# A mixture-of-experts stage that takes its 64 experts in an order worked out on the chip

**Trace summary.** How to read it: one execution, slowest core, us unless ns; L and a number is a source line. 1 busy time by engine, 2 the same in 40 slices (tenths; PEclk the granted TensorE clock), 3 DMA queues, 4 the chain that set the end, 5 groups by cost and what they waited for, 6 DMA issues and landing times.

```text
span 4402.0 us, 64806 instructions
## 1 busy us (share of the span) xinstructions
PE 3999.5 (91%) x19065; PEld 3138.5 (71%) x19066; DVE 2605.4 (59%) x3914; ACT 1797.8 (41%) x2835; POOL 648.8 (15%) x1116
## 2 busy tenths in 40 slices
PE   3888889597994899999999999999999999999999
PEld 2566668454442788878777888787878778777777
DVE  4455556623466575576566654767665656777774
ACT  3211111111101464465455553656554545566663
POOL 0000000000000222222222221222221112222221
PEclk7988889798997999999999999999999999999999
DMA  2000000100312686686686765878775767888884
GB/s 76 27 13 17 20 20 22 44 0 0 118 59 74 212 279 216 210 294 222 220 273 214 236 221 173 291 252 282 223 256 173 243 210 243 273 299 286 278 277 126
DMA packets 216506, 767.41 MB, mean 174 GB/s; under 512 B 23657, under 2 KB 27105, under 8 KB 216297
## 3 DMA queue, kind: packets, MB, share of 16 engines
q1 hardware_dynamic: 183894, 648.15, 41.5%
q0 software_dynamic: 32544, 118.38, 11.6%
HBM read 699.05 MB, written 67.39 MB: 174 GB/s over the span
## 4 chain that ended last, share of the span: by engine, by line
issue 36%; DMA 21%; POOL 6%; POOLq 5%
DMA out<-late,idx 21%; POOL late L1614 3%; POOLq L1613 2%; POOL meta L1606 2%; POOL meta L1608 1%; POOLq L1609 1%; POOLq L1634 1%; POOLq L1605 1%; POOLq L1603 1%; POOL meta L1602 0%; POOLq L1627 0%; POOLq L1632 0%; POOLq L1637 0%; POOLq L1630 0%; POOLq L1638 0%
## 5 line engine op out<-in xcount | busy, mean ns | idle before, releaser
L1376 PE MATMUL ps<-whi,xT 128*128 128x512 f32 x5136 | 1632.3, 393 | 2.1 <-DVE xT L1532 2.1
L1516 DVE TENSOR_TENSOR wlo<-late,whi 128x1024 fp32r<-128x1024 f32 x1152 | 1346.3, 1221 | 200.1 <-ACT whi L1440 196.3
L1440 ACT ACTIVATE whi<-late 128x1024 fp32r<-128x1024 f32 x1152 | 1156.2, 1061 | 148.1 <-DMA late<-in_weights 145.3
L1376 PEld LDWEIGHTS ps<-whi,xT 128*128 128x128 f32 x5136 | 967.6, 188 | 203.1 <-issue 2.5
L1376 PE MATMUL ps<-wlo,xT 128*128 128x512 f32 x2568 | 1002.4, 390 | 0.0
L1395 PE MATMUL ps<-whi,hxT 128*128 128x512 f32 x2568 | 695.2, 400 | 0.0
L1376 PEld LDWEIGHTS ps<-wlo,xT 128*128 128x128 f32 x2568 | 484.0, 188 | 97.5
L1540 DVE TENSOR_TENSOR late<-ps,late 128x256 f32<-128x256 f32 x321 | 134.7, 422 | 689.4 <-ACT late L1454 627.5
L1395 PEld LDWEIGHTS ps<-whi,hxT 128*128 128x128 f32 x2568 | 469.9, 190 | 88.0
L1454 ACT ACTIVATE late<-ps 128x256 f32<-128x256 f32 x321 | 122.5, 382 | 655.7 <-PE ps L1376 600.4
L1395 PE MATMUL ps<-wlo,hxT 128*128 128x512 f32 x1284 | 349.3, 394 | 0.0
(11 more groups left out here) (245 smaller groups left out, 4125.3 us busy)
## 6 DMA issues: line engine op xcount, KB each, us to landing
late<-in_weights SPq DMA_DIRECT2D x1152, 512.0 KB, 5.5
arena<-in_wqkv SPq DMA_DIRECT2D x48, 256.0 KB, 2.6
arena<-in_x POOLq DMA_DIRECT2D x10, 500.0 KB, 9.1
out<-arena SPq DMA_DIRECT2D x10, 500.0 KB
xn<-arena SPq DMA_DIRECT2D x10, 500.0 KB
arena<-in_wout SPq DMA_DIRECT2D x1, 4096.0 KB, 21.6
late<-in_rows SPq DMA_DIRECT2D x1, 3125.0 KB
arena<-in_x SPq DMA_DIRECT2D x6, 500.0 KB
```

Source lines behind the costliest of these rows:

```text
L1376: mm = nc.tensor.matmul(m.ps[:, i, :], m.xT[a][:, c, :], m.third[i][b][:, c, :], start=(c == 0 and (a, b) == PARTS[0]), stop=(c == DC - 1 ...
L1440: nc.scalar.activation(piece(m.whi, q), m.raw[q % RAW], ACT.Copy).then_inc(hi_done, 1)
L1516: nc.vector.tensor_tensor(piece(m.wlo, q), m.raw[q % RAW], piece(m.whi, q).bitcast(F32), ALU.subtract).then_inc(lo_done, 1)
```

**Old kernel.**

- median of 3 runs: 4395.99 us (4390.76 to 4404.95)
- profiled execution, its own time: 4403.9 us
- its span in the trace: 4402.0 us
- TensorE (PE) busy over the span: 3999.5 us (91%)
- VectorE (DVE) busy: 2605.4 us (59%)
- ScalarE (ACT) busy: 1797.8 us (41%)
- PE busy from 1440 us to the end, where the experts run: 2866.50 of 2962.00 us
- stretch 1740 to 2040 us: PE busy 294.31 us, 227 GB/s moved
- stretch 3840 to 4140 us: PE busy 287.00 us, 282 GB/s moved

**Reference program.**

```python
x = x + gnn(xn, edge_index, ...) + linear_attention(xn, ...)      # xn = layernorm(x)
x = x + ffn(layernorm(x), gate_w, w_gate, w_up, w_down)

def ffn(x, gate_w, w_gate, w_up, w_down):          # 64 experts, top 8
    scores = softmax(x @ gate_w.T)
    topk_w, topk_ids = top_k(scores, 8)
    topk_w = topk_w / (topk_w.sum(axis=-1) + 1e-20)
    # tokens sorted by expert; each expert works on its own group of tokens
    g = ragged_dot(sorted_tokens, w_gate.T, group_sizes)
    u = ragged_dot(sorted_tokens, w_up.T, group_sizes)
    o = ragged_dot(silu(g) * u, w_down.T, group_sizes)
    return (unsort(o) * topk_w).sum(over the 8 experts of a token)
```

**Change tried.**

`route` works out an order of the experts. An expert with one block gets the key 1, 2, 3, ... in turn, an expert with several the key 0.5, 1.5, 2.5, ..., and expert 0 the key 0; the rank of an expert is the number of keys below its own. So the order is expert 0, then an expert with several blocks, one with one block, one with several, and so on, and at the end what is left of the larger group. The rank of each expert makes a one-hot matrix `spot`, and two small matmuls on TensorE carry the block counts and the expert numbers into the new order. From there on `end`, `before` and the table are computed in that order. In `experts` only the weight loads change: the SyncE queue reads the expert's number for each place in the order. The new buffers share memory with buffers of earlier stages, apart from one more row of `nbi`. The core of the diff:

```diff
-    m.nbi = sb("nbi", [P, 4, E], I32)
+    m.nbi = sb("nbi", [P, 5, E], I32)
...
             n, nb, end, before, cmp, prod = (m.cnt[:, i, :] for i in range(6))
             nc.vector.tensor_copy(n, m.ps[:, 2, 0:E])
             dve.drain()
-            nc.vector.tensor_scalar(m.place[0:TP, :, :], m.place[0:TP, :, :], -1.0, None, ALU.add)
-
             nc.vector.memset(nb, 1.0)
             dve.drain()
             for j in range(1, BMAX):
                 nc.vector.scalar_tensor_tensor(nb, n, float(P * j), nb, ALU.is_gt, ALU.add)
                 dve.drain()
+            one, many, ones_before, many_before, key = (m.turn[:, i, :] for i in range(5))
+            nc.vector.tensor_scalar(one, nb, 1.5, None, ALU.is_lt)
+            nc.vector.tensor_scalar(many, nb, 1.5, None, ALU.is_gt)
+            dve.drain()
+            nc.vector.tensor_tensor_scan(ones_before, m.onesf[:, 0:E], one, 0.0, ALU.mult, ALU.add)
+            nc.vector.tensor_tensor_scan(many_before, m.onesf[:, 0:E], many, 0.0, ALU.mult, ALU.add)
+            dve.drain()
+            nc.vector.tensor_tensor(one, one, ones_before, ALU.mult)
+            nc.vector.scalar_tensor_tensor(many, many_before, -0.5, many, ALU.add, ALU.mult)
+            dve.drain()
+            nc.vector.tensor_tensor(key, one, many, ALU.add)
+            dve.drain()
+            nc.vector.memset(key[:, 0:1], 0.0)
+            dve.drain()
+            for i, v in enumerate((key, nb)):
+                nc.vector.tensor_tensor(m.own[0:E, :], v[0:E, :], m.ident[0:E, 0:E], ALU.mult)
+                dve.drain()
+                nc.vector.tensor_reduce(m.ownc[0:E, i:i + 1], m.own[0:E, :], AX, ALU.add)
+                dve.drain()
+            nc.vector.tensor_scalar(m.own[0:E, :], key[0:E, :], m.ownc[0:E, 0:1], None, ALU.is_lt)
+            nc.vector.tensor_scalar(m.carry[0:E, 0, :], m.onesf[0:E, :], m.ownc[0:E, 1:2], None, ALU.mult)
+            nc.vector.tensor_scalar(m.carry[0:E, 1, :], m.onesf[0:E, :], m.pos[0:E, 0:1], None, ALU.mult)
+            dve.drain()
+            nc.vector.tensor_reduce(m.ownc[0:E, 2:3], m.own[0:E, :], AX, ALU.add)
+            dve.drain()
+            nc.vector.tensor_scalar(m.spot[0:E, :], m.iota16[0:E, 0:E], m.ownc[0:E, 2:3], None,
+                                    ALU.is_equal).then_inc(spotted, 1)
+            nc.vector.tensor_scalar(m.place[0:TP, :, :], m.place[0:TP, :, :], -1.0, None, ALU.add)
+            expert = m.cnt[:, 7, :]
+            dve.wait_ge(ordered, 1)
+            nc.vector.tensor_copy(nb, m.ps[:, 3, 0:E])
+            nc.vector.tensor_copy(expert, m.ps[:, 3, E:2 * E])
+            dve.drain()
             nc.vector.tensor_tensor_scan(end, m.onesf[:, 0:E], nb, 0.0, ALU.mult, ALU.add)
...
+            nc.vector.tensor_copy(m.nbi[:, 4, :], expert)
...
             for h in range(2):
...
                 nc.vector.tensor_scalar(cmp, end, m.pos[:, h:h + 1], None, ALU.is_le)
                 dve.drain()
+                nc.vector.tensor_tensor(prod, cmp, nb, ALU.mult)
+                dve.drain()
+                nc.vector.tensor_reduce(s, prod, AX, ALU.add)
+                nc.vector.scalar_tensor_tensor(cmp, before, m.pos[:, h:h + 1], cmp, ALU.is_le, ALU.subtract)
+                dve.drain()
+                nc.vector.tensor_tensor(cmp, cmp, expert, ALU.mult)
+                dve.drain()
                 nc.vector.tensor_reduce(a, cmp, AX, ALU.add)
-                nc.vector.tensor_tensor(prod, cmp, nb, ALU.mult)
-                dve.drain()
-                nc.vector.tensor_reduce(s, prod, AX, ALU.add)
-                nc.vector.tensor_scalar(a, a, float(E - 1), None, ALU.min)
...
         def _(pe):
...
+            pe.wait_ge(spotted, 1)
+            for i in range(2):
+                mm = nc.tensor.matmul(m.ps[:, 3, i * E:(i + 1) * E], m.carry[0:E, i, :], m.spot[0:E, :], start=True,
+                                      stop=True)
+            mm.then_inc(ordered, 1)
...
             with sp.Fori(1, E) as e:
+                expert = sp.value_load(m.nbi[0:1, 4, bass.ds(e, 1)], min_val=0, max_val=E - 1)
                 for q in range(PIECES):
                     sp.wait_ge(lo_done, e * PIECES + (q - RAW + 1))
-                    sp.dma_start(m.raw[q % RAW], weights[bass.ds(e, 1), q].rearrange("o p n -> (o p) n")
+                    sp.dma_start(m.raw[q % RAW], weights[bass.ds(expert, 1), q].rearrange("o p n -> (o p) n")
                                  ).then_inc(w.raw_in[q % RAW], 16)
```

More of the change, by code:

```diff
@@ L244, in memory @@
     m.rngh = small(2, WINDOWS * GROUPQ).rearrange("p a (w q) -> p a w q", w=WINDOWS)
+    turn = m.rngh[:, :, :, :].rearrange("p a w q -> p (a w q)")
+    m.turn = turn[:, 0:5 * E].rearrange("p (a e) -> p a e", a=5)
+    m.own = turn[:, 5 * E:6 * E]
+    m.ownc = turn[:, 6 * E:6 * E + 4]
+    m.spot = m.rng[:, :, :].rearrange("p a b -> p (a b)")[:, 0:E // 2].bitcast(BF16)
+    m.carry = m.rng[:, :, :].rearrange("p a b -> p (a b)")[:, E // 2:E // 2 + P].bitcast(BF16).rearrange(
+        "p (k n) -> p k n", k=2)
     m.sw = sb("sw", [P, T, 6], BF16)
@@ L1196, in route @@
             "shifted", "rexped", "masked", "ranked", "tabled", "tab_out", "tab_in"))
+        spotted, ordered = sem("spotted"), sem("ordered")
         block = ctx.enter_context(nc.Block())
@@ L1290, in _ @@
                 dve.drain()
-                nc.vector.tensor_reduce(a, cmp, AX, ALU.add)
                 nc.vector.tensor_tensor(prod, cmp, nb, ALU.mult)
@@ L1294, in _ @@
                 nc.vector.tensor_reduce(s, prod, AX, ALU.add)
-                nc.vector.tensor_scalar(a, a, float(E - 1), None, ALU.min)
+                nc.vector.scalar_tensor_tensor(cmp, before, m.pos[:, h:h + 1], cmp, ALU.is_le, ALU.subtract)
+                dve.drain()
+                nc.vector.tensor_tensor(cmp, cmp, expert, ALU.mult)
+                dve.drain()
+                nc.vector.tensor_reduce(a, cmp, AX, ALU.add)
                 dve.drain()
```

**After the run.** The edit hardly moved the run time (+0.20%).

The kernel after the change took 4406.47 us (median of 20 runs, 4398.02 to 4413.14), the kernel before 4398.05 us (median of 20 runs): a ratio of 1.0020, 95% interval 1.0012 to 1.0027. It became slower by 8.4 us, 0.2%.

A forecast was written before the change was run, and what follows sets the result against it. TensorE was taken as the bound, busy 2866.50 of 2962.00 us from 1440 us on. 4396 - 38 + 7 = 4365 us, put at 4368 us for waits no order removes; range 4342 to 4396 us.

The forecast's parts named there:

- 38 us less waiting: Expert stage, before the transposes at line 1385: alternating experts cuts TensorE's 83.4 us wait to 45 us.
- 7 us more work for the order: Path to the first block: some 22 small VectorE instructions and the trip to TensorE and back add 7 us.
- 3 us for waits that no order removes: Changes of expert: each may keep a wait, so the likeliest time is 4368 us instead of 4365 us.
- TensorE's wait for VectorE's product: Before the transposes at line 1385, waiting for line 1540: 83.4 us idle, which the order can win back.
- breaking up runs of single-block experts removes the wait: Expert blocks: taking turns puts at least one conversion-free block in three, leaving 45 us of TensorE's wait.
- dense stretch: Stretch at 282 GB/s: ScalarE waited 22.8 us for weights, TensorE 12.9 us in 11 waits.
- light one: Stretch at 227 GB/s: ScalarE waited 11.1 us, TensorE 5.7 us in 3; at that rate 56 us overall.
- lag builds up along a run: Successive converting blocks: ScalarE waits for loads and VectorE falls behind; a block without conversion lets both catch up.
- Reading the expert's number ahead of the loads: SyncE queue: loading the number happens while the queue waits for a buffer, so it costs nothing.
- strongest way to the other side: Every change of expert: waits stay (1.3 us each over 63) whatever the order; only 7 us remain, 4403 us.

**Why the prediction was wrong.**

The prediction was 4368 us, 28 us below the 4396 us that the kernel before had on record: 38 us less waiting, 7 us more work for the order, and 3 us for waits that no order removes. It came out 8.4 us slower than before, ratio 1.0020 (1.0012 to 1.0027).

**The main cause.** The change puts 6.2 us of small VectorE instructions on the path to the first block and wins back next to nothing. From the copy of the counts to the finished table it is 8.6 us before and 14.8 us after, and TensorE's first expert matmul comes 36.7 us after that copy before, and 42.4 to 44.2 us in the seven traces with the new instructions. TensorE's wait for VectorE's product, which the order should have cut to 45 us, went from 83.4 us to 78.9 us, and to 76.2 us in a second profile. With the new instructions but the old order it was 74.6 us, so these differences are those between single executions.

**The step that failed: that breaking up runs of single-block experts removes the wait.** A weight conversion for the next expert is always done in the last block of the current one. So the block of a single-block expert converts, and the block ahead of it, the last one of some other expert, converts as well, whatever the order (only the first and the last expert of an order stand apart). What counts in the main is the number of single-block experts, and it is 28. Both orders have exactly 28 converting blocks behind another one; such a block took 30.0 or 29.5 us before and 29.9 us after, where TensorE alone needs 26.45 us. In these blocks stand 69.5 us of the wait before the change and 69.5 us after it. The prediction saw a dense stretch with 12.9 us of waits and a light one with 5.7 us and took the runs for the reason. The dense stretch has five such blocks and the light one two: 2.6 and 2.9 us for each, the same price. It was the number in the stretch, and an order of experts can change the number in the whole by no more than one, at its end.

**That lag builds up along a run** was the thought behind it, and the chip shows no such thing: with all 28 single-block experts in one run at the end, the first 13 of the 27 converting blocks behind another one took 29.9 us in the mean and the last 14 29.7 us. A block without conversion ahead of a converting one does help that one, which is at 26.45 us in either kernel. But the block of a single-block expert has a converting block ahead of it in any order, so this help never reaches it.

**Where the order does count, the prediction had it the wrong way round.** That one long run was the fastest of the three orders: 4394.44 us, 0.9987 of before (0.9976 to 0.9998), with the same added work as the alternating order. Its stage from the first expert matmul to the end took 2934.7 us, against 2952.1 and 2948.6 us alternating. Where two or more converting blocks follow each other, some of the lag spills into the block without conversion behind them. Alternating, there are 28 such blocks, 26.91 and 26.74 us in the mean of two traces instead of 26.45 us; with one long run there is one, and 27 converting blocks pay instead of 28.

**What the wait is made of.** In a converting block behind another, the first load for the next expert can be issued only when the low pieces of the down weights have left a raw buffer, some 4 us into the block, and then the 18 loads (9.4 MB) are issued one by one as buffers come free, over the 26.42 us of the first row below. Behind a block without conversion the first pieces lie ready: in the block from 1923.29 us of the kernel after, ScalarE takes the first four back to back in 3.90 us. In the block behind it, from 1949.77 us, ScalarE takes each piece as it lands, and VectorE follows; TensorE's third pair of transposes waits behind them (start us, length us):

```profile
1953.67 26.42 SPq L1405 DMA_DIRECT2D late<-in_weights  x18
...
1966.76 1.06 ACT L1489 ACTIVATE whi<-late 128x1024 fp32r<-128x1024 f32 x1 [1.88 <-DMA late<-in_weights]
...
1967.85 5.01 DVE L1565 TENSOR_TENSOR wlo<-late,whi 128x1024 fp32r<-128x1024 f32 x4 [1.59 <-ACT whi L1489]
...
1968.03 1.06 ACT L1489 ACTIVATE whi<-late 128x1024 fp32r<-128x1024 f32 x1 [0.21 <-DMA late<-in_weights]
...
1969.28 1.06 ACT L1489 ACTIVATE whi<-late 128x1024 fp32r<-128x1024 f32 x1 [0.19 <-DMA late<-in_weights]
...
1970.55 1.06 ACT L1489 ACTIVATE whi<-late 128x1024 fp32r<-128x1024 f32 x1 [0.21 <-DMA late<-in_weights]
...
1972.78 0.42 DVE L1589 TENSOR_TENSOR late<-ps,late 128x256 f32<-128x256 f32 x1
...
1973.25 0.44 PE L1434 MATMUL ps<-ident,late 128*128 128x128 f32 x2 [2.40 <-DVE late L1589]
```

Four pieces come 1.25 to 1.27 us apart, VectorE converts the four back to back, and only then does it get to the product that TensorE waits for. With half the bytes loaded, such a block took 27.7 us instead of 29.9 us; with half the columns converted on VectorE 28.3 us; with both halved 26.45 us, and TensorE's waits were gone (0.9 us in all, the kernel at 4299.94 us). Loads and conversions are links of one chain through six raw buffers, and neither alone is the limit. ScalarE's rounding, 1.06 us for a piece, is a link as well; no run varied it. The conversion itself, 1221 ns for 1024 columns and 693 ns for 512, agrees with the Trainium skill, "VectorE: DVE Perf Modes", section "The TRN2 errata", whose formula for an fp32 addition of two tensors, (N + 151) / 0.96 ns, gives 1224 and 691 ns as an estimate; the operation here is a subtraction. The pace of 1.27 us for 512 KB is 413 GB/s; the Trainium skill, "DMA: Bandwidth & Descriptors", section "Bandwidth", puts the ceiling of the ports at 435 GB/s, and the trace stays below it.

**What held.** The work for the order was estimated at 7 us and measured 6.2 us. Reading the expert's number ahead of the loads cost nothing to be seen: ScalarE's wait for weights is 144.9 us after the change against 145.3 us before. The prediction's strongest way to the other side, that these waits stay whatever the order and only the added work remains, gave 4403 us and came near, by luck in part, since its reason was only half right: the waits don't come with each of the 63 changes of expert, but with the 28 blocks of single-block experts and, to a small part, the block behind.

**What stays open.** 6.2 us are placed; the timed differences are 8.4 us and, in a second comparison of the same two kernels, 13.3 us (ratio 1.0025, 1.0013 to 1.0037). In the profiles the stage from the first expert matmul to the end was 2952.1 and 2948.6 us with the alternating order, and 2957.8 and 2954.2 us with the order 0 to 63, so they show no loss there but a gain of some 6 us in the mean, which would about cancel the 6.2 us. So the traces place the added work, but they don't add up to the timed loss. The granted clock does not explain it: its mean over a run was 0.954 in both sets of runs of the kernel after, and 0.953 and 0.954 in two sets of the kernel before. The stages ahead of the routing alone differ by 17 us among the eight profiles (the counts are copied at 1393.8 to 1411.2 us), so single profiles can't tell where the rest of the loss lies, or whether the alternating order causes some of it.

**What to carry to other kernels.**

Before changing an order, write down which neighbours cost time, and count them in both orders: a cost that each small item brings with it, whoever stands ahead of it, is not removed by shuffling. Count also what spills over into the neighbour behind: grouping all 28 single-block experts made that happen once instead of 28 times, and was the fastest of the three orders (0.9987 of before). Two stretches with different waits give a reason only after they are divided by the number of events in them; here both came to under 3 us for each event. If the same wait is to be cut, it has to be cut within the event: against the kernel before, half the bytes of the weights were worth 67 us, half of VectorE's conversion 46 us, and both together 98 us, in single runs that left that part of the work out.

**What the runs showed of the hardware.**

Some of the waits cost more than their length, because TensorE's clock fell beside them. After the 2.40 us wait that ended at 1973.25 us, stretches of the kernel after show this:

```profile
1973.30:1974.70 1.40, 1.40 (x7) 1.17 (x8) 1.40 (x4) 1.40 (x2) 0.98 (x5) 0.98 1.03 410
1974.70:1978.10 3.40, 3.40 (x9) 2.64 (x8) 3.40 (x5) 2.54 (x4) 2.45 (x3) 0.51 1.03 388
1978.20:1980.60 2.40, 2.40 (x12) 1.97 (x11) 2.40 (x3) 0.00 (x0) 1.18 (x1) 1.00 0.82 265
```

The granted clock is 0.51 from 1974.70 to 1978.10 us, that is the lower level of 1.2 GHz, and full again behind it. The block was 4.35 us longer, 2.40 us of waiting and 1.95 us more of busy time; 3.40 us at half the clock come to about 1.7 us of that, an estimate from these rows. There were 10 such stretches among the expert blocks before the change and 10 after it, each beside a wait of 1.9 us or more, though not every such wait had one (10 of the 21 waits above 1.8 us in the trace after), and none in the three runs with less loading or converting, where no wait before the transposes was longer than 1.4 us.
